# Second low-rank products of a transformer layer issued in pairs on the two halves of the array's rows

**Profiler page.** One profiled execution on the slowest core, in us unless ns is written; L12 is line 12 of the kernel. 1 busy time (PEld: TensorE's weight loads), 2 busy tenths in 40 slices (PEclk: granted clock), 3 DMA queues, 4 the chain that ended last, 5 costly groups with the idle time before them and its releaser, 6 DMA issues.

```text
span 3122.3 us, 45393 instructions; the slowest of 8 cores (3116.2 to 3122.3 us)
## 1 busy us (share of the span) xinstructions
PE 2886.8 (92%) x13289; PEld 1306.9 (42%) x13556; DVE 1552.2 (50%) x2529; ACT 1223.6 (39%) x1701; POOL 328.8 (11%) x450
## 2 busy tenths in 40 slices
PE   1669899999999989989989989999999999999997
PEld 1334344444444434434434434444444444444442
DVE  3643477377377367367467457545534213213314
ACT  3650265266266266266266356355520000001000
POOL 0000011110100101101100000001111111111110
PEclk9879999999999999999999999999999999999997
DMA  7522243643634724544553221253448657756754
GB/s 223 196 78 41 34 58 46 84 50 51 83 47 57 80 49 62 69 60 62 61 68 52 35 38 35 51 204 135 143 161 267 230 184 250 233 184 200 243 185 152
DMA packets 109459, 354.36 MB, mean 113 GB/s; under 512 B 12456, under 2 KB 12456, under 8 KB 90024
## 3 DMA queue, kind: packets, MB, share of 16 engines
q1 hardware_dynamic: 62856, 266.45, 24.7%
q0 software_dynamic: 46368, 85.00, 23.0%
HBM read 388.14 MB, written 81.79 MB: 151 GB/s over the span
## 4 chain that ended last, share of the span: by engine, by line
PE 85%; DVE 5%; issue 4%; ACT 3%; DMA 2%; DVEq 0%; ACTq 0%; SPq 0%; POOLq 0%
PE bank L436 40%; PE bank L467 28%; PE bank L293 7%; PE bank L307 7%; DMA tri_sb<-tri 1%; ACT e L554 1%; PE bank L364 1%; DVE bst L668 1%; ACT xsn L515 1%; PE bank L372 1%; PE bank L315 1%; DVE t L704 1%; DVE t L702 1%; DVE q L749 1%; DVE t L701 1%
## 5 line engine op out<-in xcount | busy, mean ns | idle before, releaser
L436 PE MATMUL bank<-xnT,wb 128*128 128x512 bf16 x6035 | 1503.0, 383 | 31.6 <-ACT xnT L526 19.7
L554 ACT ACTIVATE e<-bank,small 128x512 bf16<-128x512 f32 x1088 | 841.6, 776 | 605.6 <-PE bank L293 475.3
L436 PEld LDWEIGHTS bank<-xnT,wb 128*128 128x128 bf16 x6144 | 605.0, 99 | 736.5 <-issue 52.3
L467 PE MATMUL bank<-aoT,wo 128*128 128x512 bf16 x3504 | 839.1, 379 | 4.4 <-issue 0.9
L741 DVE TENSOR_TENSOR esum<-esum,e 128x512 fp32r<-128x512 f32 x840 | 580.8, 691 | 306.1 <-ACT e L554 254.1
L467 PEld LDWEIGHTS bank<-aoT,wo 128*128 128x128 bf16 x3584 | 344.8, 98 | 417.5 <-issue 17.0
L307 PE MATMUL bank<-e,vt 128*128 128x512 bf16 x1021 | 390.8, 383 | 72.8 <-DVE q L749 41.5
L293 PE MATMUL bank<-q,kt 128*128 128x512 bf16 x1088 | 415.7, 382 | 3.3 <-DVE q L717 2.3
L583 ACT ACTIVATE sq<-d 128x512 f32<-128x512 bf16 x124 | 77.8, 627 | 670.4 <-DVE d L788 670.4
L1010 POOL DMA_DIRECT2D wb<-wqkv x192 | 102.3, 534 | 1844.0 <-PE bank L436 1803.9
L762 DVE TENSOR_TENSOR h<-bank,h 128x512 f32<-128x512 f32 x128 | 88.0, 688 | 398.6 <-PE bank L467 392.3
(11 more groups left out here) (81 smaller groups left out, 1171.8 us busy)
## 6 DMA issues: line engine op xcount, KB each, us to landing
wo<-wos SPq DMA_DIRECT2D x128, 1024.0 KB, 4.9
wb<-wqkv POOLq DMA_DIRECT2D x192, 256.0 KB, 9.4
xs<-x SPq DMA_DIRECT2D x16, 2048.0 KB, 9.3
wos<-wo POOLq DMA_DIRECT2D x128, 256.0 KB, 12.9
h<-xt SPq DMA_DIRECT2D x128, 256.0 KB, 5.0
out<-h SPq DMA_DIRECT2D x128, 256.0 KB, 7.4
aod<-q SPq DMA_DIRECT2D x28, 512.0 KB, 2.6
aoT<-aod SPq DMA_DIRECT2D x4, 3584.0 KB, 17.2
```

The costliest lines, as they stand in the source:

```text
L436: m = nc.tensor.matmul(pbank[n % 2], wblk[blk_slot(b)][:, (ci % 8) * 128:(ci % 8 + 1) * 128], xchunk(g, ci), start=(ci == 0), stop=(ci == ...
L467: m = nc.tensor.matmul(pbank[u % 2], wob[u % NW][:, ci * 128:(ci + 1) * 128], src, start=(ci == 0), stop=(ci == NCH - 1))
L554: nc.scalar.activation(ering[step % 4][:, :], sbank[step % 2], AF.Exp, bias=cvals[:, 3:4], scale=cvals[:, 2:3]).then_inc(s_ex, 1)
```

**Timings so far.**

| | before |
|---|---|
| measured time, median of 3 | 3127.68 us (3125.71 to 3127.91) |
| the profiled execution: its own time, its span | 3123.85 us, 3122.3 us |
| TensorE matmuls, busy in the span | 2886.8 us (92%) |
| TensorE weight loads | 1306.9 us (42%) |
| VectorE | 1552.2 us (50%) |
| ScalarE | 1223.6 us (39%) |
| GpSimd | 328.8 us (11%) |
| granted TensorE clock, mean of each core | 0.978 to 0.979 |
| projection matmuls (line 467), share of the chain that ended last | 28% |
| second low-rank products (line 364): count, busy | 128, 54.5 us |
| their adds (line 860): count, busy | 128, 85.6 us |

**Task.**

```python
# one layer: attention, then a low-rank mixture of four experts; both read a layer norm
x = x + attn(layernorm(x), Wq, Wk, Wv, Wo)   # 32 heads of 128, 8 K/V heads, rope, causal
x = x + lora(layernorm(x), A, B, Wr)

def lora(x, A, B, Wr):                       # 4 experts, rank 16: 64 middle values
    flat = x.reshape(-1, 4096)
    gates = softmax(top2(flat @ Wr.T))       # the other two experts get 0
    mid = einsum('tf,erf->ter', flat, A)     # first low-rank product
    all_deltas = einsum('ter,eor->teo', mid, B) * 1.0
    return sum(gates[:, :, None] * all_deltas, axis=1)   # second low-rank product
```

**Change tried.** The second products of two neighbouring blocks are issued one behind the other, the first with rows 0 to 63 of the array, the second with rows 64 to 127, into two neighbouring banks. A unit with four of them has a pair behind projection matmul 13 and one behind 29, where it had one behind 5, 13, 21 and 29; a unit with two has one pair behind 29. The wait for the adds stands once, ahead of a pair, and covers both banks. The last group's products are issued in the same pairs. VectorE's and SyncE's programs are as they were.

```diff
--- before.py
+++ after.py
@@ -352,17 +352,20 @@
             else:
                 e.wait_ge(s_rr, 3 * (ROPE_NO[u] + 1))
 
-        def delta(d):
+        def delta_pair(d):
+
             g, j = divmod(d, 32)
             if d % 32 == 0:
                 e.wait_ge(s_gte, g + 1)
             if d == 0:
                 e.wait_ge(s_bcat, 16)
             if d >= 4:
-                e.wait_ge(s_la, d - 3)
-            p0 = 64 * (j % 2)
-            nc.tensor.matmul(dbank[d % 4], bcat[p0:p0 + 64, (j // 2) * 128:(j // 2 + 1) * 128],
-                             gmidT[p0:p0 + 64, :], start=True, stop=True).then_inc(s_dl, 1)
+                e.wait_ge(s_la, d - 2)
+            block = slice((j // 2) * 128, (j // 2 + 1) * 128)
+            nc.tensor.matmul(dbank[d % 4], bcat[0:64, block], gmidT[0:64, :],
+                             start=True, stop=True).then_inc(s_dl, 1)
+            nc.tensor.matmul(dbank[d % 4 + 1], bcat[64:128, block], gmidT[64:128, :],
+                             start=True, stop=True).then_inc(s_dl, 1)
 
         def mid_product(u):
             g, j = divmod(u, 32)
@@ -472,8 +475,10 @@
                     tick(ka, s)
                 if u == 0 and ci == 15:
                     v_transposes(NU - 1)
-                if ci % 8 == 5 and len(dl) > (ci // 8 - (4 - len(dl))) >= 0:
-                    delta(dl[ci // 8 - (4 - len(dl))])
+                if ci == 13 and len(dl) == 4:
+                    delta_pair(dl[0])
+                if ci == 29 and len(dl):
+                    delta_pair(dl[-2])
                 if ci == 6 and j == 1 and g:
                     token_stats(g - 1)
                 if ci == 8 and j == 2:
@@ -489,8 +494,8 @@
         mid_product(NPU - 1)
         token_stats(NG - 1)
         gmid_transposes(NG - 1)
-        for d in range(96, 128):
-            delta(d)
+        for d in range(96, 128, 2):
+            delta_pair(d)
 
     def scalar_program(e):
         def normalise(n, between):
```

**Effect.** Change in run time: -0.67%.

The kernel after the change takes 3106.85 us (median of 6 runs, before 3127.80 in the same comparison); the ratio is 0.9933, with a 95% interval of 0.9919 to 0.9948, so 16 to 25 us less. One of the six runs of each kernel was in a slower state (3487.15 and 3224.16 us); the ratio leaves such runs out, and so do the kernel times of the experiments; without them the medians are 3105.72 and 3127.68 us. The profiled execution has a span of 3104.1 us, where before had 3122.3. The forecast was faster by 14 us, 3108 to 3120; the way was right, the size too small.

A forecast was written before the change was run, and what follows sets the result against it. TensorE was taken to set the pace in the output projection; 48 pairs at 0.555 us instead of 0.85 save 0.295 us each, 14.2 us, with nothing gained or lost elsewhere, giving 3113.5 us, between 3108 and 3120.

The forecast's parts named there:

- The passage is paid once per pair: Output projection on TensorE: each of 48 pairs enters and leaves half height once, saving 0.209 us, 10.0 us without any overlap.
- The second product adds 0.13 us to a pair: Output projection: the two streams overlap, so a pair costs 0.555 us where two singles cost 0.85.
- Nothing is gained behind the last unit: Last 32 products: no gain, since VectorE adds them in 19.22 us without a gap, 0.60 us each.
- The adds in twos: Inside a unit: the later two adds come just ahead of the residual add, about 0.7 us later; priced at nothing.
- The feared 0.6 us in each of 27 units: Projection units: no overlap, and bunched adds and stores hold TensorE for one add, about 3144 us; slower 0.04.
- some 16 us: Output projection: the saving over 48 pairs if the two products overlap more than assumed.

**Why the way was right and the size too small.**

The main cause of the gain is that two second products next to each other cost TensorE as much time as one alone, about 0.42 us. The stretch from the first to the last centred copy shrank from 998.5 to 978.3 us, 20.2 us for the 48 pairs inside the projection, and the kernel went from 3127.80 to 3106.85 us (3127.68 to 3105.72 without the one long run of each, as in the table). Two experiments split it into halves:

| the two products of a pair | stretch of the projection, us | kernel, us, median without long runs |
|---|---|---|
| single, four places in a unit (before) | 998.4 to 998.5 | 3127.68; 3125.88 beside the experiments |
| one projection matmul between them | 998.4 to 998.5 | 3124.91 |
| next to each other, on the same half of the rows | 988.4 to 988.5 | 3115.48 |
| next to each other, on the two halves (the change) | 978.3 to 978.5 on six cores, 979.5 on two | 3105.72 |
| the same, with a wait between them | 978.2 to 978.3 on seven cores, 979.3 on one | 3105.39 |

1. *The passage is paid once per pair, 48 x 0.209 = 10.0 us: right.* The prediction read from two units of the kernel before (8.82 us with four single products, 7.12 us without) that one costs 0.425 us: its own stream of 0.216 us and 0.209 us for the passage, in which the array goes from full-height weights (128 rows) to half-height ones (64 rows) and back. With both products on the same half, so that only the passage is shared, the stretch lost 998.5 - 988.4 = 10.1 us. The Trainium skill, page "TensorEngine Tiling (Array Packing)", section "Key Properties", says that a change of the tiling mode drains TensorE; the trace agrees in that 0.32 us, not 0.216, lie from the start of a half-height product to the next full-height one. With both products on the same half the loads show what is lost: ahead of the first half-height load and of the full-height load after the pair the loader stands idle for 0.42 us, and each starts with its matmul; only the load between two half-height products runs beside a stream. That the two unhidden loads of about 0.1 us are all of the 0.209 us was not tested apart, and neither was whether the drain is part of it.

2. *The second product adds 0.13 us to a pair, 48 x (0.216 - 0.13) = 4.1 us saved by the overlap: wrong, and the failing step.* It adds nothing that can be seen: in the changed kernel the two products of each of the 48 pairs, on the slowest core, start within 0.01 us, and with the same half for both the second starts 0.22 to 0.23 us later and the stretch is 10.1 us longer. So the streams side by side gave 10.1 us, not 4.1, and the sum is 20.2 instead of 14.2. The Trainium skill, page "TensorE: Matmul & The Clock Gate", section "Why this matters for your kernels", gives starts at most 4 ns apart for products on different row groups; the trace agrees: 0.00 to 0.01 us, as fine as it shows.

3. *Where the 0.13 us had come from.* They were read behind the last unit of the projection, where the products of the last group of tokens follow alone and the second of four products back to back ended 0.71 - 0.58 = 0.13 us after the first. There each product had its own wait, TensorE had been idle for 1.00 us, and the granted clock was 0.50; in the projection TensorE is busy and the clock 1.00. With a wait put back between the two products of a pair, the second started 0.12 us late in that place, and 0.01 us late inside the projection, where the unit kept its 7.98 us. So the number was true, but of the wait, and of a place unlike the projection; and the changed kernel has no wait between the two products of a pair at all. That in the projection the wait is dealt with while earlier matmuls still stream would explain why it costs nothing there; that is not shown, and neither is it whether the idle time or the lower clock lets it show.

4. *Nothing is gained behind the last unit, where VectorE's adds set the pace: right.* The 32 adds took 19.22 us before and after.

5. *The adds in twos, the later ones ahead of the residual add, cost nothing: right.* In the changed kernel no TensorE instruction inside the stretch waited for such an add on any core, and the residual add came 0.6 us later within its unit (3.09 us behind the first low-rank product, 2.49 before), where the prediction gave 0.7. With one projection matmul between the two products the adds also come in twos, and the stretch was that of the kernel before to 0.1 us. The feared 0.6 us in each of 27 units, which the prediction put at 3144 us, did not come. That sum was also too high by its own terms: it went with no overlap, where the passage still saves 10.0 us, so it should have been about 3134.

6. *The range ended too early.* It stopped at 3108, and for more overlap the prediction named "some 16 us". Complete overlap, 48 x 0.425 = 20.4 us, or about 3107, followed from its own rows and lay outside: one row was taken as the size of the overlap.

**What to carry to other kernels.**

Count half-height matmuls inside a full-height stream by groups that stand next to each other, not one by one: here a group of two paid its passage once (0.21 us), and two products on the two halves next to each other took the time of one; a single full-height matmul between them took all of it back. When the size of an overlap is read from the trace, read it where the engine is as busy, and at the same granted clock, as in the place to be forecast, and look at what stands between the two instructions: a gap seen behind an idle wait can belong to the wait, and the range should reach to full overlap.

**What the runs showed that was not expected.**

A wait that was already fulfilled cost 0.12 us between two products when TensorE came out of an idle wait at a granted clock of 0.50 (0.13 us in the next pair, against 0.03 without the wait), and 0.00 to 0.01 us in the middle of the projection at 1.00. And a half-height product paid nothing for its weights behind another on the same rows: its load began 0.01 us after the first product's start, and the second started 0.23 us after the first, close to one stream of 0.216 us.
